# Branch, routing and engine orders of a six-layer kernel, with the turn of a unit ahead of the outputs before it

## What was changed

The `If` on TensorE in stage D goes behind the projection and the warming matmuls; the general path projects again. Routing in stage C runs batch by batch and finds the two experts from the logits; key and value products of D, their copies and the bias product move to earlier places and other banks. In A, three warming matmuls and in C five go; a few orders on VectorE, ScalarE and TensorE change. In D the queries of batch 1 follow the first block reduction on VectorE, and on TensorE the turn of each unit stands ahead of both parts of the preceding unit's outputs.

```diff
 # ScalarE
-            exps("B_", 0)
             e.wait_ge(sem("late_in"), 32)
             ...                                   (three sums of |ffn| as before)
-            exps("B_", 1)
+            for b in range(B):
+                exps("B_", b)
...
+            e.wait_ge(sem("D_k"), 1)
+            e.activation(KX[:, :, :].rearrange("p s k -> p (s k)"), PS[:, 1, :], ACT.Copy).then_inc(sem("D_kx"), 1)
+            xn_transposed(2, 1)
+            for b in range(B):
+                e.wait_ge(sem("C_buf"), b + 1)
+                e.activation(buf[:, :, b, :], PS[:, 4 * b, 0:E * SLOTS]..., ACT.Copy).then_inc(sem("C_bufs"), 1)
+                e.wait_ge(sem("C_lg"), b + 1)
+                e.activation(lg[:, b, :], lg[:, b, :], ACT.Exp, accum_out=lsum[:, b:b + 1]).then_inc(sem("C_exp"), 1)
...
 # VectorE, second attention
-            peaks("B_", 0)
+            peak_of("B_", 0)
             rotated_queries(1)
+            spread_of("B_", 0)
             block_peaks("B_", 1)
+            peaks("B_", 1)
             divide("B_", 0)
-            peaks("B_", 1)
 # VectorE, routing: now by batch, from the logits instead of their exponentials
+            two_experts(0)
+            normalise(2, 1)
+            ready = one_hot(0)
+            dispatch(0, ready)
+            two_experts(1)
+            ready = one_hot(1)
+            dispatch(1, ready)
+            combine(0)
+            combine(1)
             kept_any()
 # VectorE, into the third attention
-            first_batch("C_")
-            second_batch("C_", 3)
+            residual("C_", 0)
+            moments(0)
+            normalise(3, 0)
+            residual("C_", 1)
+            moments(1)
+            queries_of_D(0)
+            normalise(3, 1)
...
-            queries_of_D(0)
+            block_peaks_of_D(0, 0)
             queries_of_D(1)
-            block_peaks_of_D(0, 0)
             peaks_of_D(0, 0)
...
             with e.If(e.value_load(most[0:1, 0:1], min_val=0, max_val=NT) > NS):
+                e.wait_ge(sem("D_out"), B)
                 for b in range(B):
                     general(b)
+                e.wait_ge(sem("D_again"), B)
             both_batches("D_", 4)
 # TensorE, first attention
+                if meanwhile:                      # in outputs(), ahead of sums(p, b, 2)
+                    meanwhile()
                 sums(p, b, 2)
                 values(p, b, VA, 1)
-                if meanwhile:
-                    meanwhile()
...
-            e.wait_ge(sem("A_va"), 1)
             e.wait_ge(sem("list_pool"), 4)
             ...                                   (two products of the list of tiles)
-            keep_warm("A_blocks", PS[:, 7, :])
+            e.wait_ge(sem("A_va"), 1)
             e.wait_ge(sem("pool_ones"), 3)
             turn("A_", 0)
 # TensorE, routing
             logits(0)
             project_one("B_", 1, part(selfw, SELF, "wo"), None)
-            keep_warm("B_norm")
-            logits(1).then_inc(sem("C_logits"), 1)
...
+            mm(PS[:, 1, :], part(cross, CROSS, "wk"), ctxS...).then_inc(sem("D_k"), 1)
+            logits(1)
+            counts(0)
             for t in range(B * NS):
+                last = mm(PS[:, 5, t * P:(t + 1) * P], ctxS[:, t, :], part(cross, CROSS, "wv"))
             last.then_inc(sem("D_v"), 1)
+            gather(0)
+            counts(1)
+            gather(1)
...                                                (in the expert products, after the third quarter)
+                if i == 2:
+                    e.wait_ge(sem("D_bias"), B * NS)
+                    mm(PS[:, 4, :], onesb[0:1, :], biasS...).then_inc(sem("D_bx"), 1)
...
 # TensorE, third attention
             kept(0, 0, range(G))
+            queries(0)                             # transpose and wq product of batch 0
             scores_of_D(0, 0)
+            queries(1)
             e.wait_ge(sem("qb1"), 3)
             kept(0, 1, (0, 1, 3))
             keep_warm("D_blocks", PS[:, 6, :])
...
             shift_of_D(0, 0)
+            turn_of_D(0, 1)
             outputs_of_D(0, 0, 0)
-            turn_of_D(0, 1)
             outputs_of_D(0, 0, 1)
...                                                (the same for the turns (1, 0) and (1, 1))
-            with e.If(e.value_load(most[0:1, 0:1], min_val=0, max_val=NT) > NS):
-                for b in range(B):
-                    e.wait_ge(sem(f"on{b}"), 3)
-                for b in range(B):
-                    general(b)
-            for b in range(B):
-                mm(S[:, b, 0:P], ones[0:1, :], part(rows, ROWS, "bproj"), stop=False)
-            for b in range(B):
-                e.wait_ge(sem(f"on{b}"), 3)
-                mm(S[:, b, 0:P], OC[:, b, :], part(cross, CROSS, "wo"), start=False).then_inc(sem("D_out"), 1)
-            keep_warm("D_norm")
+            project_all("D_out")                   # the two loops above
+            keep_warm("D_norm")
+            with e.If(e.value_load(most[0:1, 0:1], min_val=0, max_val=NT) > NS):
+                for b in range(B):
+                    general(b)
+                project_all("D_again")
```

More of the change, by code:

```diff
@@ L442, in _ @@
                              accum_out=wabs[:, m:m + 1]).then_inc(sem("wabs"), 1)
-            exps("B_", 1)
             for b in range(B):
-                xn_transposed(2, b)
-            e.wait_ge(sem("C_lg"), 1)
-            e.activation(lg[:, :, :], lg[:, :, :], ACT.Exp).then_inc(sem("C_exp"), 1)
+                exps("B_", b)
+            xn_transposed(2, 0)
+            e.wait_ge(sem("D_k"), 1)
[3 more added lines that the diff above has]
+                e.wait_ge(sem("C_buf"), b + 1)
+                e.activation(buf[:, :, b, :], PS[:, 4 * b, 0:E * SLOTS].rearrange("p (e s) -> p e s", e=E),
+                             ACT.Copy).then_inc(sem("C_bufs"), 1)
+                e.wait_ge(sem("C_lg"), b + 1)
+                e.activation(lg[:, b, :], lg[:, b, :], ACT.Exp, accum_out=lsum[:, b:b + 1]).then_inc(sem("C_exp"), 1)
+            e.activation(avec[:, 0:2], part(scanw, SCAN, "ld"), ACT.Exp).then_inc(sem("decay_exp"), 1)
             e.wait_ge(sem("pool_zero"), ZEROED)
@@ L453, in _ @@
             for s in range(B * NS):
-                e.activation(VX[:, s, :, 0:DH], D[:, s * P:(s + 1) * P].rearrange("p (h d) -> p h d", d=DH),
+                e.activation(VX[:, s, :, 0:DH], PS[:, 5, s * P:(s + 1) * P].rearrange("p (h d) -> p h d", d=DH),
                              ACT.Copy).then_inc(sem("D_va"), 1)
[L456 to L460, removed]
-            for b in range(B):
-                e.wait_ge(sem("C_buf"), b + 1)
-                e.activation(buf[:, :, b, :], T[:, b, 0:E * SLOTS].rearrange("p (e s) -> p e s", e=E),
-                             ACT.Copy).then_inc(sem("C_bufs"), 1)
             e.wait_ge(sem("C_ct"), 1)
@@ L471, in _ @@
                 e.activation(t, t, ACT.Relu).then_inc(sem("C_h"), 1)
+                if i == 2:
+                    e.wait_ge(sem("D_bx"), 1)
+                    e.activation(biasX[:, :, :].rearrange("p s k -> p (s k)"), PS[:, 4, :], ACT.Copy)\
+                        .then_inc(sem("D_biasx"), 1)
             for b in range(B):
                 xn_transposed(3, b)
-            e.wait_ge(sem("D_bx"), 1)
-            e.activation(biasX[:, :, :].rearrange("p s k -> p (s k)"), PS[:, 7, :], ACT.Copy).then_inc(sem("D_biasx"), 1)
             exps_of_D(0, 0)
@@ L538, in residual @@
                 e.wait_ge(sem(p + "out"), b + 1)
-                out = S[:, b, 0:P] if p == "C_" else PS[:, 4 * b + 2, 0:P]
+                out = (O, D)[b][:, 2 * P:3 * P] if p == "C_" else PS[:, 4 * b + 2, 0:P]
                 link(e.tensor_tensor(X[:, b, :], X[:, b, :], out, ALU.add))
@@ L547, in block_peaks, with peak_of @@
                                 AX.X, ALU.max, apply_transpose=True).then_inc(sem(f"blocks{b}"), 1)
-            def peaks(p, b):
+            def peak_of(p, b):
                 e.wait_ge(sem(f"turned{b}"), AT[p] + 1)
@@ L554, in peaks, with spread_of @@
                     .then_inc(sem(f"peak{b}"), 1)
+            def spread_of(p, b):
                 e.wait_ge(sem(f"peak{b}"), AT[p] + 1)
@@ L558, in peaks @@
                                 ALU.mult).then_inc(sem(f"spread{b}"), 1)
+            def peaks(p, b):
+                peak_of(p, b)
+                spread_of(p, b)
             def divide(p, b):
@@ L577, in normalise @@
                                 ALU.mult).then_inc(sem("xn"), 1)
-            def first_batch(p):
-                residual(p, 0)
-                moments(0)
             def both_batches(p, n, factor=None):
@@ L598, in both_batches @@
                     normalise(n, b)
[L600 to L604, removed]
-                if meanwhile:
-                    meanwhile()
-                normalise(n, 1)
             e.wait_ge(sem("x_in"), 16)
@@ L683, in _, with logits_of, two_experts, one_hot @@
             moments(1)
+            ex = part(const, CONST, "expert")
+            def logits_of(b):
```

(107 more changed lines are left out.)

## The computation

```python
def reference(x, ctx_1024, mask, ...):            # x: 2 x 128 x 128, ctx_1024: 2 x 2048 x 128
    x = x + _L0_xattn_ref(_layernorm(x), ctx_1024, ctx_1024, ...)   # stage A: 16 heads of 8, causal
    x = x + _L0_attn_ref(_layernorm(x), ...)                        # stage B: the same with rotary positions
    x = x + _L0_ffn_ref(_layernorm(x), ...)                         # stage C: 8 experts, top 2, 20 places each
    x = x + _L1_xattn_ref(_layernorm(x), ctx_1024, mask, ...)       # stage D: only keys with mask != 0
    x = x + _L1_attn_ref(_layernorm(x), ...)                        # stage E: gated convolution and scan
    x = x + _L1_ffn_ref(_layernorm(x), ...)                         # stage F: quantised gated layer
    return x

# of stage C:
    probs = softmax(x @ Wr + br);  topk_p, topk_e = top_k(probs, 2)
    # a token goes to place pos of its expert if pos < 20; h = relu(buf @ W1 + b1); y = h @ W2 + b2
    # the two results of a token are added, weighted by topk_p
# of stage D:
    scores = where(mask, (x @ Wq) * SCALE @ (y @ Wk).T, -inf)
    out = softmax(scores) @ (y @ Wv) @ Wproj + bproj
```

## Baseline

| what | value |
|---|---|
| median of three runs | 147.33 us (145.69 to 150.41) |
| the profiled execution | 145.74 us, span 143.6 us |
| TensorE matmuls (PE) | busy 110.9 us, 77% |
| VectorE (DVE) | busy 80.8 us, 56% |
| ScalarE (ACT) | busy 36.6 us, 25% |
| chain that ended last | PE 56%, DVE 22%, ACT 8%, issue 7% |
| mean granted TensorE clock | 0.918 |

### Its profile

The page is one execution under the profiler, slowest core; times in us unless marked ns, Lnnn a source line. Parts: engine busy times, 40 slices in busy tenths (PEclk is TensorE's granted clock), DMA queues, the critical chain, the costliest instruction groups (busy, mean ns, idle before and its releaser), DMA issues.

```text
span 143.6 us, 2860 instructions
## 1 busy us (share of the span) xinstructions
PE 110.9 (77%) x1185; PEld 69.3 (48%) x1186; DVE 80.8 (56%) x193; ACT 36.6 (25%) x86; POOL 31.4 (22%) x60
## 2 busy tenths in 40 slices
PE   6788798988969687998969767768945998992022
PEld 2244355643516355997735444635434275751022
DVE  0656766786746649953355674574030542947872
ACT  3321326011905014242020051424500151000210
POOL 8753101111001399996110000000000100010000
PEclk9999999999977978999995999999997799999655
DMA  4989995000000000000000000000000000000001
GB/s 129 363 292 389 430 427 184 5 0 0 5 0 0 2 0 2 5 0 2 5 0 0 5 0 0 5 0 5 0 5 7 0 0 0 0 0 5 0 0 37
DMA packets 3226, 8.27 MB, mean 58 GB/s; under 512 B 357, under 2 KB 1673, under 8 KB 2954
## 3 DMA queue, kind: packets, MB, share of 16 engines
q1 hardware_dynamic: 3066, 7.66, 14.3%
q10 hardware_dynamic: 144, 0.40, 0.9%
HBM read 7.92 MB, written 0.13 MB: 56 GB/s over the span
## 4 chain that ended last, share of the span: by engine, by line
PE 56%; DVE 22%; ACT 8%; issue 7%; POOL 3%; DMA 3%; POOLq 1%; DVEq 0%; another core or an unknown queue 0%; ACTq 0%
PE PS L977 28%; PE PS L1283 6%; PE PS L1033 4%; PE PS L1242 3%; PE PS L1262 3%; DMA X<-in_x 3%; POOL rstd L310 2%; PE PS L1016 2%; ACT PR L399 2%; PE PS L1041 2%; DVE xn L576 2%; PE PS L1206 2%; DVE blocks L831 2%; PE PS L982 2%; PE PS L1052 2%
## 5 line engine op out<-in xcount | busy, mean ns | idle before, releaser
L977 PE MATMUL PS<-onesb 128*128 128x512 bf16 x76 | 21.6, 424 | 1.3 <-POOL onesb L294 1.3
L305 POOL TENSOR_TENSOR rstd<-veps,neghalf 128x2 f32<-128x2 f32 x2 | 1.4, 698 | 54.0 <-DVE veps L596 54.0
L977 PEld LDWEIGHTS PS<-onesb 128*128 128x128 bf16 x76 | 7.7, 108 | 11.2 <-issue 5.3
L831 DVE TRANSPOSE_TENSOR_REDUCE blocks<-PS 128x64 f32<-128x2048 f32 x4 | 9.3, 2317 | 4.6 <-PE PS L1242 4.6
L399 ACT ACTIVATE PR<-PS 128x512 f32<-128x512 f32 x16 | 8.3, 602 | 14.1 <-PE PS L1262 14.1
L310 POOL TENSOR_TENSOR rstd<-veps,neghalf 128x1 f32<-128x1 f32 x8 | 4.4, 557 | 32.5 <-DVE veps L571 32.5
L392 ACT ACTIVATE PR<-PS 128x512 f32<-128x512 f32 x16 | 8.3, 602 | 12.8 <-PE PS L1033 12.8
L545 DVE TRANSPOSE_TENSOR_REDUCE blocks<-PS 128x64 f32<-128x2048 f32 x4 | 9.3, 2315 | 3.4 <-PE PS L1016 3.4
L409 ACT ACTIVATE xnT<-PS 128x128 f32<-128x128 f32 x10 | 2.8, 278 | 28.9 <-PE PS L982 28.9
L1041 PE MATMUL PS<-PR,oneV 128*32 128x128 f32 x128 | 6.8, 298 | 0.9 <-ACT PR L392 0.7
L576 DVE TENSOR_SCALAR xn<-X,mv,rstd 128x128 f32<-128x128 f32 x12 | 4.4, 382 | 5.4 <-POOL rstd L310 3.5
(11 more groups left out here) (226 smaller groups left out, 214.4 us busy)
## 6 DMA issues: line engine op xcount, KB each, us to landing
w<-in_w SPq DMA_DIRECT2D x4, 512.0 KB, 8.0
w<-in_w SPq DMA_DIRECT2D x2, 1024.0 KB, 11.7
scanw<-in_scanw SPq DMA_DIRECT2D x1, 906.0 KB, 13.6
ffn<-in_ffn SPq DMA_DIRECT2D x1, 768.0 KB, 15.0
const<-in_const ACTq DMA_DIRECT2D x1, 387.5 KB, 3.4
selfw<-in_selfw SPq DMA_DIRECT2D x1, 384.0 KB, 3.7
first<-in_first SPq DMA_DIRECT2D x1, 321.0 KB, 4.0
cross<-in_cross SPq DMA_DIRECT2D x1, 256.0 KB, 3.9
```

The lines of the kernel that those rows point to most:

```text
L831: link(e.tensor_reduce(blocks[:, f, :, 0:J * Q4], PS[:, 4 * f:4 * f + 4, :].rearrange("p t (u r) -> p t u r", r=32), AX.X, ALU.max, apply_ ...
L977: return e.matmul(out, lhsT, rhs, start=start, stop=stop, skip_group_check=True)
```

## Timing with the edit

The kernel now needs 5.3% more time.

The changed kernel is slower: 154.38 us (median of 4 runs, 153.94 to 161.61) against 148.87 us (4 runs, 145.69 to 151.9). The ratio, 1.053 with a 95% interval of 1.038 to 1.067, is taken over the fast runs alone, those within 1.5% of the fastest of their kernel. The profiled execution took 153.94 us, its span 151.7 us, 8.1 us more than before. The forecast of slower held; its size, and so its range, did not.

A forecast was written before the change was run, and what follows sets the result against it. The prediction took the kernel as a chain through TensorE, VectorE and ScalarE with little slack. Its terms summed to about +3 us, giving 150.3 us, range 146.8 to 153.3; faster 0.13, same 0.37, slower 0.50.

The forecast's parts named there:

- Routing by batch: Stage C: vector chain behind the second logits stays about as long, batches running one after the other; +0.3 us with bias product.
- First and second attention: First: about 1.1 us ahead of batch 0's turn leaves the path; second: batch 0's shift starts later, half comes back, +0.4.
- Start of the third attention: Stage D: scores end about 1.3 us earlier, but the turn waits for the second query tile and warming; net +1.8 us.
- Turns ahead of the outputs: Stage D: all outputs of a unit wait for the turn and its block maxima, 0.6 us in each of three units; +1.9.
- The branch at the end: End of stage D: the 3.73 us branch leaves TensorE's path, VectorE has its own; -0.7 us, +0.2 net with the clock.
- The give-back by the clock: End: the branch's gain of 0.7 us is lost again if the clock falls before the scan; +0.2 us net.

## Afterwards

### Why the prediction had the direction and missed the size

The changed kernel is slower mainly because TensorE's clock is at half (1.2 instead of 2.4 GHz) when the expert products begin, and these products don't bring it back. The 64 of the first expert layer take 14.0 us instead of 7.3, and the stretch from the transposes of the combine weights (the weights by which a token's expert results are added) to the residual behind the experts takes 22.52 us instead of 14.76. That is 7.76 of the 8.1 us that the span grew; the other gains and losses nearly cancel. With warming matmuls put into TensorE's last wait ahead of the experts, the products took 7.6 us and the stretch 15.59 us: about 6.9 of the 7.76 us are the clock's. The other 0.8 us stayed in that run; the bias product, which now stands among the expert products, is in it, and a start at half clock. It was not taken apart.

That the kernel came out slower, as forecast, is partly luck: without these 7.8 us, forecast at +0.3, the measured terms add up to +0.3 us.

**Routing by batch, forecast at +0.3 us.** This step failed. It counted VectorE's chain, and as such it was near (10.98 us from the router product to the transposes of the combine weights, 10.43 before). What it left out is what the new order does to TensorE. Before, the key and value products of the third attention ran in one piece (51.57 to 55.2 us) behind the logits, and the clock, which fell to half early in them, was back by their end. Now the key product runs earlier; the value products end at about 51.7 us, and what follows them is cut into pieces by waits for VectorE, the last of them 1.9 us long (54.0 to 55.9 us). The clock, back by 53 us, falls again as the experts start; in two variants with the same order it fell at 51 us and was still at half when they did. It isn't the five warming matmuls that the change took out: putting only these back left the products at 14.0 us, and the kernel before without them kept 7.3 us. So the cause is in the new order of routing. Which part of it matters more, the earlier key product or the cut between the batches, was not tried apart.

On this the Trainium skill, page "TensorE: Matmul & The Clock Gate", section "Part 1: The HAM clock gate (the 'warmup' mystery)", says that "the default state is throttled, and activity releases the throttle". The traces agree for the key and value products (0.50 until 55 us, then 0.93 from 55 to 56 us in the kernel before) and for the eight warming matmuls ahead of the experts (0.50 until 61 us, 1.00 from 62 us). For the expert products of 64 columns they don't: TensorE was busy 4.00 of the 4.00 us from 60 to 64 us and the clock stayed at 0.50; it came back at 73 us, in the second expert layer.

**First and second attention, forecast at -1.1 and +0.4 us.** The first was right (-1.3 us at the last residual of that attention). The second had the wrong sign: up to the router product of batch 0 the gain had grown to 2.0 us. The delay of batch 0 was there (the second block reduction starts 7.71 us behind the first, 6.89 before), but more than it came back: the shift of batch 1 took 1.14 us instead of 1.88, at full clock instead of half, and no longer waits behind a division. The shift before, then after:

```profile
41.21 1.88 PE L1033 MATMUL PS<-spread,ones 32*128 32x512 f32 x8 [1.24 <-DVE spread L556]
40.07 1.14 PE L1038 MATMUL PS<-spread,ones 32*128 32x512 f32 x8 [0.99 <-DVE spread L557]
```

**Start of the third attention, forecast at +1.8 us.** The mechanism was right: TensorE's wait for the second query tile, now behind the block reduction on VectorE, holds up the turn. The scores come earlier (5.65 to 4.08 us, -1.6), the stretch with the turn is longer (4.61 to 8.21 us, +3.6), net +2.0. That the size fits is partly luck. The turn starts 5.15 us behind the start of the block reduction instead of 2.59, a delay of 2.6 us where 3.1 were forecast; the other 1.0 us came behind the turn, where the clock was at 0.50 (87 to 90 us), which the forecast did not have. With TensorE's wait for the second query tile put behind the turn, the +3.6 shrank to +0.1.

**Turns ahead of the outputs, forecast at +1.9 us.** The wait was right, the term too small: +2.7 us (25.97 against 23.28). With the turns put back the stretch took 23.27 us. TensorE now idles 1.8 us per unit, up to the block maxima, instead of 1.2: the 0.6 us of the forecast. But the three parts of the stretch, one for each early turn (from block reduction to block reduction, the last to the reciprocal), grew by 1.93 (6.20 to 8.13), 0.29 and 0.47 us. What the forecast lacked is the clock in the first: at 94 to 96 us it was 0.50, and the outputs of that unit ran at half speed. In the other two the clock was 1.00, and they cost less than 0.6 us each. In a run that kept the turns ahead and only moved the wait for the query tile it stayed low from 96 to 112 us and the stretch took 31.04 us.

**The branch at the end, forecast at -0.7 us, +0.2 with the clock.** The term was mis-sized: the residual now starts 2.49 us behind the last reciprocal and not 5.68, a gain of 3.2 us. The forecast let only 0.7 of TensorE's 3.73 us come back, so it gave VectorE's branch most of the rest; that branch fits into the 1.15 us between the end of the division (117.98) and the residual (119.13). TensorE's own branch now falls into its wait for the norm and is hidden but for at most 0.45 us: its first transposes start 3.24 us behind the residual, 2.79 before. The give-back by the clock didn't happen in the profiled execution (32.57 us from there to the end, 32.28 before), but in the five profiles of its variants it did, at 2.0 to 3.7 us (34.32 to 36.00 against 32.28 us; in the kernel before the clock was at half from 110 to 113 us, mostly under warming matmuls).

The Trainium skill, page "Runtime: NRT & Kernel Launch", section "Instruction fetch mechanics", says that a taken branch whose target is not at hand "forces a DMA fetch of the target page before execution can continue". TensorE's stall of 3.73 us may be of this kind, for skipping the general path is a jump: between 105.5 and 109.3 us the trace has two DMA packets, both of queues for instructions. Whether TensorE waited for them no run here shows.

The terms forecast add up to +3.5 us, taken as about +3; the measured ones give -1.5 (up to the combine weights) + 7.8 - 1.6 + 3.6 + 2.7 - 3.2 + 0.3 = +8.1 us.

### What to carry to other kernels

When an order of work is cut finer for the sake of another engine, look at what TensorE does just before its next long stage, and ask at which clock that stage will start. A stage of narrow products may not lift the clock by itself, however busy it looks, so a wait ahead of it can cost far more than its own length (here 1.9 us of wait, about 7 us in the products and behind them); a long run of wider products just ahead of it, such as the key and value products here, is worth keeping together. Before placing an instruction ahead of others in one queue, compare when its inputs come with when the others could start.

### What the runs showed of the hardware

TensorE can be busy for 100% of a stretch and stay at half clock: 64 products with 128x128 f32 weights and 64 columns kept it at 0.50 for 14 us in four of the eight traces, and at 1.00 for 7.3 to 7.6 us in the other four. In each trace the level that the clock had 0.3 us behind their start held to their end. Why they do not lift it stays open. Skipping the general path at a branch stalled TensorE for 3.73 us in the kernel before (3.46 us in its variant without five warming matmuls), and cost VectorE at most 1.15 us.
